# Up filter along w in 32-row by 64-column TensorE tiles, in three groups of matmuls instead of four

**Profile.** The page is one execution under the profiler, slowest core; times in us unless marked ns, Lnnn a source line. Parts: engine busy times, 40 slices in busy tenths (PEclk is TensorE's granted clock), DMA queues, the critical chain, the costliest instruction groups (busy, mean ns, idle before and its releaser), DMA issues.

```text
span 2764.9 us, 48306 instructions
## 1 busy us (share of the span) xinstructions
PE 2538.8 (92%) x14090; PEld 1183.8 (43%) x14090; DVE 1863.1 (67%) x2162; ACT 1653.0 (60%) x3136; POOL 539.7 (20%) x629
## 2 busy tenths in 40 slices
PE   5999999999999999999999996699999999999994
PEld 2333333333333333333333332465555555555552
DVE  6788778778778878788778782255555555555552
ACT  1677777767777777677777675254434544444541
POOL 3211221221221221221220200022122221122220
PEclk7999999999999999999999998799999999999997
DMA  2133223223223223223223221012333323333323
GB/s 50 36 65 69 46 57 71 53 47 70 55 46 72 53 49 69 52 50 69 52 51 69 51 38 30 24 39 76 95 91 103 91 76 82 100 91 98 85 69 106
DMA packets 174897, 179.60 MB, mean 65 GB/s; under 512 B 36617, under 2 KB 137993, under 8 KB 174857
## 3 DMA queue, kind: packets, MB, share of 16 engines
q1 hardware_dynamic: 174856, 179.09, 28.6%
HBM read 67.81 MB, written 50.89 MB: 43 GB/s over the span
## 4 chain that ended last, share of the span: by engine, by line
PE 82%; ACT 6%; DVE 5%; issue 4%; DMA 1%; SPq 0%; POOL 0%; ACTq 0%; DVEq 0%; POOLq 0%
PE banks L1170 23%; PE banks L1182 19%; PE banks L1328 7%; PE banks L1315 6%; ACT probs L786 5%; PE banks L1339 3%; PE banks L1266 3%; PE banks L1097 2%; PE banks L1282 2%; PE banks L1298 2%; PE banks L1276 1%; PE banks L1094 1%; PE banks L1086 1%; PE banks L1107 1%; DVE a_w L1060 1%
## 5 line engine op out<-in xcount | busy, mean ns | idle before, releaser
L945 DVE TENSOR_REDUCE neg_max<-banks 128x1 f32<-128x1024 f32 x1024 | 1236.8, 1223 | 295.9 <-PE banks L1159 292.9
L786 ACT ACTIVATE probs<-banks 128x512 f32<-128x512 f32 x2048 | 1092.7, 599 | 402.3 <-PE banks L1170 399.3
L1170 PE MATMUL banks<-qs,ks 50*128 50x512 f32 x2048 | 789.8, 458 | 61.1 <-ACT probs L786 60.0
L1159 PE MATMUL banks<-ks,qs 48*128 48x512 f32 x2048 | 796.1, 465 | 14.1 <-DMA ks<-parts 10.5
L1170 PEld LDWEIGHTS banks<-qs,ks 50*128 50x128 f32 x2048 | 330.1, 188 | 742.9 <-ACT probs L786 427.9
L1182 PE MATMUL banks<-probs,v_ones 128*32 128x512 f32 x4096 | 561.4, 621 | 0.0
L1159 PEld LDWEIGHTS banks<-ks,qs 48*128 48x128 f32 x2048 | 333.9, 190 | 31.6 <-DVE neg_max L945 17.2
L1328 PE MATMUL banks<-probs,v_new 128*128 128x512 f32 x512 | 262.5, 611 | 0.0
L1315 PE MATMUL banks<-ks,qs 128*128 128x512 f32 x768 | 247.6, 434 | 3.3 <-DVE ks L1009 1.7
L1040 DVE TENSOR_REDUCE neg_max<-banks 128x1 f32<-128x1024 f32 x128 | 156.7, 1224 | 104.2 <-PE banks L1315 104.1
L1035 DVE COPY probs<-banks 128x512 f32<-128x512 f32 x128 | 88.5, 691 | 151.5 <-PE banks L1339 151.5
(11 more groups left out here) (175 smaller groups left out, 2533.8 us busy)
## 6 DMA issues: line engine op xcount, KB each, us to landing
qs<-parts SPq DMA_DIRECT2D x384, 64.0 KB, 2.3
ks<-parts SPq DMA_DIRECT2D x384, 64.0 KB, 2.3
up_dram<-centered SPq DMA_DIRECT2D x64, 256.0 KB, 3.2
z_h<-up_dram SPq DMA_DIRECT2D x64, 256.0 KB, 4.4
down_dram<-parts SPq DMA_DIRECT2D x128, 128.0 KB, 2.2
v_ones<-down_dram SPq DMA_DIRECT2D x32, 512.0 KB, 4.8
x_in<-in_x SPq DMA_DIRECT2D x16, 512.0 KB, 3.3
heads_out<-pv SPq DMA_DIRECT2D x256, 32.0 KB
```

Source lines behind the costliest of these rows:

```text
L786: nc.scalar.activation(probs[:, g % RING, q, :], banks[:, ring_bank(i, j), :], ACT.Exp, scale=SCALE0).then_inc(s_exp, 1)
L945: nc.vector.tensor_reduce(neg_max[:, p % 2, j, c:c + 1], banks[:, 2 * j:2 * j + 2, :].rearrange("n a m -> n (a m)"), AX_X, ALU.max, negate ...
L1159: ins = nc.tensor.matmul(banks[:, 2 * (t % 2) + k, :], qs[r:r + KROWS, p, c * P:(c + 1) * P], ks[r:r + KROWS, p, k * HALF:(k + 1) * HALF], ...
L1170: nc.tensor.matmul(bank, ks[r:r + KROWS + 2, p, c * P:(c + 1) * P], qs[r:r + KROWS + 2, p, k * HALF:(k + 1) * HALF], start=True, stop=True ...
```

**Old kernel.**

- time, median of three runs: 2767.63 us
- profiled execution, its time: 2766.57 us
- its span in the trace: 2764.9 us
- PE busy, whole span: 2538.8 us (92%)
- DVE busy: 1863.1 us (67%)
- ACT busy: 1653.0 us (60%)
- PE's share of the chain that ended last: 82%
- 1800 to 2600 us: PE, DVE, ACT busy: 747.67, 434.73, 370.28 us of 800
- granted TensorE clock in that stretch: 1.00 of full speed
- 2700 to 2765 us: PE busy, granted clock: 30.62 us of 65, 0.69

**Reference program.**

```python
def _sep_upfirdn(x, k, up, down, pad):
    x = _fir1d(x, k, up, down, pad[0], pad[1], axis=3)
    x = _fir1d(x, k, up, down, pad[0], pad[1], axis=2)
    return x
...
out = input + bias[None, :, None, None]
upf = up_filter * UP                                    # UP = 2, 12 taps
out = _sep_upfirdn(out, upf, UP, 1, UP_PAD)             # 32 x 32 -> 64 x 64
out = jax.nn.leaky_relu(out, NEG_SLOPE) * FLRELU_SCALE
out = _sep_upfirdn(out, down_filter, 1, DOWN, DOWN_PAD) # 64 x 64 -> 32 x 32
```

**Patch.** An up_w job's weights before are 64 rows by 128 columns (two blocks of 32 input rows, each with 64 output places), and two jobs with different rows form a group: four groups, in slots 13, 16, 17 and 19. After, a job has four row tiles to choose from (32 input rows each) and is two matmuls of 32 rows by 64 columns, for the two column halves. Jobs 0 to 3 make one half of the blocks, 4 to 7 the other. The groups are (0, 1) in slot 13 and (2, 3) in slot 15, over two banks each, and (4, 5, 6, 7) over four banks in slot 18. The leaky ReLU goes over two, two and four banks instead of two each time; `var0` of the normalization goes from slot 15 to 17; down_w2 and down_w3 go from banks 2 and 3 to 6 and 7; the store of `d_w` follows the new order.

```diff
+GROUPS = [("up_h0", "up_h1"), ("up_h2", "up_h3"), ("up_w0", "up_w1"), ("up_w2", "up_w3"), ("up_w4", "up_w5", "up_w6", "up_w7"),
+          ("down_w0", "down_w1"), ("down_w2", "down_w3")]
...
-    (12, "mean0", "next", 6), (13, "up_w0", "last", 6), (13, "up_w1", "last", 7), (15, "var0", "next", 6), (16, "up_w2", "last", 6),
-    (16, "up_w3", "last", 7), (17, "up_w4", "last", 2), (17, "up_w5", "last", 3), (19, "up_w6", "last", 6), (19, "up_w7", "last", 7),
-    (20, "down_w0", "last", 2), (20, "down_w1", "last", 3), (22, "down_w2", "last", 2), (22, "down_w3", "last", 3),
+    (12, "mean0", "next", 6), (13, "up_w0", "last", 6), (13, "up_w1", "last", 7), (15, "up_w2", "last", 6), (15, "up_w3", "last", 7), (17, "var0", "next", 6),
+    (18, "up_w4", "last", 2), (18, "up_w5", "last", 3), (18, "up_w6", "last", 6), (18, "up_w7", "last", 7),
+    (20, "down_w0", "last", 2), (20, "down_w1", "last", 3), (22, "down_w2", "last", 6), (22, "down_w3", "last", 7),
...
-                            sp.dma_start(down_dram.rearrange("w (r b e d k) c -> r d e w b (k c)", r=2, b=2, e=2, d=2)[q // 2, q % 2, e],
-                                         d_w[WS * q:WS * (q + 1), :, :].rearrange("p (b e k) c -> p e b (k c)", b=2, e=2)[:, e])\
+                            sp.dma_start(down_dram.rearrange("w (q e k) c -> q e w (k c)", q=4, e=2)[q, e],
+                                         d_w[WS * q:WS * (q + 1), 8 * e:8 * e + 8, :].rearrange("p k c -> p (k c)"))\
...
-                    for k in range(4):
-                        if m == (15, 18, 19, 21)[k] and last:
-                            moved_b(dve, i, f"up_w{2 * k}", f"up_w{2 * k + 1}")
-                            quarter = a_w[:, :, 4 * k:4 * k + 4, :]
-                            nc.vector.scalar_tensor_tensor(quarter, quarter, SLOPE, quarter, ALU.mult, ALU.max).then_inc(s_leaky, 1)
+                    for k, (slot, blocks, e) in enumerate(((15, slice(0, 2), 0), (17, slice(2, 4), 0), (20, slice(0, 4), 1))):
+                        if m == slot and last:
+                            moved_b(dve, i, *[f"up_w{4 * e + a}" for a in range(4)[blocks]])
+                            part = a_w[:, blocks, e, :]
+                            nc.vector.scalar_tensor_tensor(part, part, SLOPE, part, ALU.mult, ALU.max).then_inc(s_leaky, 1)
...
                 elif kind == "up_w":
                     if k == 0:
                         pe.wait_ge(s_upin, 4 * 16 * i)
-                    r = k % 2
-                    ins = nc.tensor.matmul(bank, up_m[64 * r:64 * r + 64, 2 * r:2 * r + 2, :].rearrange("p b o -> p (b o)"),
-                                           z_h[64 * r:64 * r + 64, 4 * (k // 2):4 * (k // 2) + 4, :].rearrange("p k c -> p (k c)"),
-                                           start=True, stop=True)
+                        pe.sem_inc(s_passed, 1)
+
+                    a, rows = k % 4, slice(WS * (k % 4), WS * (k % 4 + 1))
+                    for e in range(2):
+                        first = 8 * (k // 4) + 4 * e
+                        ins = nc.tensor.matmul(bank[64 * e:64 * e + 64, :], up_m[rows, a, :],
+                                               z_h[rows, first:first + 4, :].rearrange("p k c -> p (k c)"), start=True, stop=True)
                 elif kind == "down_w":
-                    b = k % 2
-                    pe.wait_ge(s_leaky, 4 * (i - 1) + 2 * (k // 2) + 2)
+                    e = k % 2
+                    pe.wait_ge(s_leaky, 3 * (i - 1) + k // 2 + 2)
                     pe.sem_inc(s_passed, 1)
                     for q in range(4):
-                        first = 8 * (k // 2) + 4 * (q % 2)
-                        ins = nc.tensor.matmul(bank[TILE * q:TILE * (q + 1), :], down_m[64 * b:64 * b + 64, b, :],
-                                               a_w[64 * b:64 * b + 64, q // 2, first:first + 4, :].rearrange("p k c -> p (k c)"),
-                                               start=True, stop=True)
+                        ins = nc.tensor.matmul(bank[TILE * q:TILE * (q + 1), :], down_m[64 * e:64 * e + 64, e, :],
+                                               a_w[64 * e:64 * e + 64, q, k // 2, :], start=True, stop=True)
```

More of the change, by code:

```diff
@@ L272, in build @@
         z_h = z_h[:, :].rearrange("p (k c) -> p k c", c=P)
-        a_w = a_w[:, :].rearrange("p (s k c) -> p s k c", s=2, c=P)
+        a_w = a_w[:, :].rearrange("p (a e n) -> p a e n", a=4, e=2)
         d_w = d_w2[:, 0:UP * HS * WS]
@@ L838, in move_b @@
                 elif kind == "up_w":
-                    ins = nc.scalar.activation(a_w[:, k % 2, 4 * (k // 2):4 * (k // 2) + 4, :], bank.rearrange("p (k c) -> p k c", c=P),
-                                               ACT.Copy)
+                    ins = nc.scalar.activation(a_w[:, k % 4, k // 4, :], bank, ACT.Copy)
                 ins.then_inc(s_bmoved[BANK_B[name]], 1)
@@ L1018, in move_b @@
                         dve.wait_ge(s_downst, 8 * 16 * (i - 1))
-                    at_w = 4 * (2 * (k % 2) + k // 2)
-                    ins = nc.vector.tensor_copy(d_w[:, at_w:at_w + 4, :], by_chunk)
+                    ins = nc.vector.tensor_copy(d_w[:, quarter, :], by_chunk)
                 elif kind == "down_h":
@@ L1238, in job_b @@
                 bank, own = banks[:, BANK_B[name], :], BANK_B[name]
-                paired = kind in ("up_h", "up_w", "down_w")
-                for other in ([name, kind + str(k + 1)] if paired else [name]) if not (paired and k % 2) else []:
+                group = next((names for names in GROUPS if name in names), (name,))
+                for other in group if name == group[0] else []:
                     at = BANK_B[other]
```

**Predicted.** TensorE was taken to set the time, busy 747.67 us of 800 between 1800 and 2600 us. The terms summed as 2767.6 - 17.0 - 5.9 - 6 + 4 + 1 = 2743.7 us; predicted 2744, 8 in 10 between 2734 and 2757.

**Effect.** Change in run time: -1.1%.

The changed kernel takes 2739.45 us (median of four runs, 2736.48 to 2742.23) against 2767.03 us of the kernel before, a ratio of 0.9894 with a 95% interval of 0.988 to 0.9907. The run profiled took 2736.48 us. Repeated later beside new runs of the kernel before, both on one other chip, it took 2732.41 us against 2769.67, a ratio of 0.9868 (0.9845 to 0.9891).

What follows compares the result with a forecast made beforehand.

Steps and rivals of the forecast that it cites:

- A group costs one stream, and one of four goes: up_w on TensorE: four banks in eight tiles should cost 1.06 us like two; one group fewer saves 17.0 us.
- The wait for var0's move goes: Second stage: var0 in slot 17 frees bank 6 in time for its successor, saving 5.9 us.
- The wait of down_w for the leaky ReLU mostly goes: Before down_w2: leaky ReLU ends about 6.3 us after the large group starts, down_w2 comes about 7.3; saves 6 of 7.9.
- Given back, 4 us, because h comes too late for qk: VectorE slot 21 delayed: h ends about 9.3 us after group start, qk wants it at 9.2; costs 4 us.
- The tail grows by 1 us: Behind the last image, a pure chain: the longer leaky ReLU adds about 1 us.
- The way to the other side: up_w: four-row-block tiles stream only four at once, half pace; 8.5 us an image, 2835 us; slower by over 0.2%: 0.06.

**Why the prediction held, and where its terms were off.**

The main cause is TensorE's queue in the loop of the second stage: an image takes 2.57 us less, 58.81 to 56.25, which is 37.8 us over the fifteen intervals of that loop. More of it came from the new order of the jobs (1.64 us an image, measured with the order alone and the old tiles) than from the four banks that now share one stream (0.92, the difference between that run and the changed kernel). The new tiles in the old order gave 0.07 us an image and no faster kernel, a ratio of 1.0018.

The starts of TensorE's instructions in one image of both traces add up to the whole of it. The group that went is 1.25 us: it held TensorE for 1.06, it came 0.53 us after the transposes in front of it where a value product comes after 0.44, and the value product behind a group takes 0.96 us to the next transposes where it takes 0.86 elsewhere. The place of var0 is 0.78 us: the group that waited for its move came 0.50 us sooner after the transposes, and the product behind var0 0.28 sooner. The wait for the leaky ReLU is 0.54 us. The three groups left hold TensorE 1.02, 1.02 and 1.04 us and not 1.06 each, 0.10 in all. Against them stands 0.11 us by which the first group came later. That is 1.25 + 0.78 + 0.54 + 0.10 - 0.11 = 2.56 us. Over the loop, with the two parts that concern the next image 14 times and the others 15 times, it is 37.7 us of the 37.8.

The experiments agree with these parts. With var0 alone put back an image took 0.68 us more. With the old tiles in the new order, where two pairs of up_w jobs run back to back in one slot, the second pair held TensorE for 0.87 us longer than the merged group does, and an image took 0.92 more; the new order saves the other 0.38 of the group that went even so, the cost around a slot of its own among it. The Trainium skill, "TensorEngine Tiling (Array Packing)", section "Key Properties", says that a change of the tiling mode drains TensorE; the 0.09 and 0.10 us around each tiled group are in keeping with it, and no run here tells a drain from another cause.

Point by point:

- **A group costs one stream, and one of four goes, 17.0 us.** Right in mechanism. The four-bank group in eight tiles holds TensorE 1.04 us where two banks in two tiles held it 1.06. The size was too small inside the loop: with 0.19 us around it the group that went saved 1.25 us in each of 15 images, 18.8 us. It was too large for the last image, whose filters run alone behind the loop: there the time grew.
- **The wait for var0's move goes, 5.9 us.** Right that it goes, but too small. The term took the idle time for the whole of what var0 cost. With var0 put back an image took 0.68 us more, 9.5 us over 14 images, with only 0.34 us of idle time shown. The group behind the wait came 0.38 us later, and var0 itself stood in TensorE's way for 0.31 us longer in its old slot. Read off the kernel before, both come to 0.78 us, 10.9 over 14 images.
- **The wait of down_w for the leaky ReLU mostly goes, 6 us.** It went, for the reason given only in part: that the piece would end about 6.3 us after the group's start and down_w2 come at 7.3 (measured 5.51 and 7.21) was right, but it holds because the piece moved ahead of two other moves in VectorE's queue. Put behind them again it made an image 1.61 us longer. The prediction also passed over the new banks of down_w2: with the old ones an image took 0.72 us more, since TensorE then waits for the moves that the leaky ReLU delays. The idle time went from 7.9 us to 1.5, all of that behind the last image, so the 6 us are right for the idle time. But the wait was worth 0.54 us an image, 8.1 over the loop's 15.
- **Given back, 4 us, because h comes too late for qk.** This step failed. It held that the longer leaky ReLU delays the normalized input h past the first product of the next layer that needs it. h ended 8.02 us after the large group's start, not 9.3, and the first qk product started at 9.19, as counted (9.2). Nothing waited. The count took four moves at 0.595 us and a leaky ReLU at twice 1.222, with gaps on top, and came to 6.3 us for the end of the leaky ReLU; in a row the four moves take 2.06 us and the long leaky ReLU 2.29, and it ended after 5.51. The two down_w moves and h behind it took 2.51 us where the count had 3.0.
- **The tail grows by 1 us.** It grew by 2.8. About 1.2 of it lies between the arrival of the filter's input and down_w2 (13.22 us against 12.05), 0.6 in the load in front of it, and the rest behind down_w2. The granted clock goes with a part of it: in the kernel before it rose to 0.82 and 0.91 in the two stretches that hold the down filter along w (2737 to 2740 and 2740 to 2746 us), behind twelve up_w instructions that kept it busy for 4.58 us; in the changed kernel, with gaps of 1.25 us between three shorter groups, it stayed at 0.50, the lower of its two levels (1.2 GHz), and the first down_w group took 2.08 us, not 1.21. With the old tiles in the new order, where the last eight up_w instructions kept TensorE busy for 3.67 us, it rose too, to 0.76 in the 6 us behind them; in all six traces with the new tiles it stayed at 0.50 there, that in the old order among them. No run isolates what decides it.
- **The way to the other side, 2835 us, if tiles on four row blocks did not stream together.** It did not happen: 16 instructions on four row blocks and two column blocks hold TensorE 1.04 us.

That the sum, 2743.7 us, came so near the 2739.45 measured is in part luck: errors offset one another. The loop gave 37.8 us where the terms had about 25 in it (17.0 + 5.9 + 6 - 4); the tail cost 1.8 more than allowed, and the stretch ahead of the loop, which had no term, was 4.9 us longer in the first trace of the changed kernel. Beside a new set of runs of before, the kernel came out 37 us faster (2732.41 against 2769.67), nearer to what the loop shows.

**What to carry to other kernels.**

Small tiles of TensorE were worth next to nothing for being small (0.07 of 58.81 us an image); they paid when more banks streamed at once, and for that the banks had to be free and their readers ready together. Count a wait of the bottleneck engine by the distance between the starts of its neighbours with and without the wait, and not by the idle time shown. In the three kernels in which down_w2 waited, an image lost 0.19 us more than the idle time, whether that was 0.35, 0.53 or 1.42 us; the old place of var0 cost 0.78 us where 0.42 showed, since the job itself stood in the way for longer there. And when an instruction grows on another engine, look at what stands in front of it and behind it in that queue: one slot's difference in the place of the leaky ReLU cost 1.61 us of the 2.57 us gained per image, and the changed banks were needed so that the delayed moves did not become the next wait.

**What the runs showed that was not expected.**

- The order of jobs was worth more than the change of tiles that gives the change its name, 1.64 against 0.92 us an image.
- The untouched part ahead of the loop varied by 8.6 us among eight profiles (the loop begins between 1836.0 and 1844.6 us), while one of the loop's fourteen full intervals repeats within 0.07 us in the same traces of before and after. For a change inside a loop the interval is the sharper measure.
- In the sparse tail of the changed kernel TensorE's granted clock was lower (0.50 and not 0.82 and 0.91), and the work that was left took longer: 2.08 us for a group and not 1.21. It was so in all six traces with the new tiles, and in neither of the two with the old ones, which kept TensorE busy for 4.58 and 3.67 us at a stretch just before the down filter.
- The first up_w group waits 0.10 us longer for neg_mean in every kernel with the new code (16.7 to 16.9 us and not 15.2), which takes back about what the three shorter groups give.
